# Masks written into PSUM, weights of the keys spread before they are normalised, and a rearranged tail

## The edit

The masked score is written into the score's PSUM bank by a predicated copy, and the top and the exponentials read that bank; there are two score banks (the weights of layer 1 that all users share move from PSUM to SBUF for it). The weights go to all partitions as kept exponentials, with the inverses of the sums in two more columns, and the pooled users are multiplied by the inverse at the end of a group. The spreads by PE take 32 rows of the array each instead of all 128. The last two pairs go through layer 2 in plain fp32, with no split. ACT and POOL pool seven pairs instead of twelve (POOL makes four products before the last group's inverse and three after it), DVE pools five more; layer 2's relu of pairs 8 to 15 goes from ACT to DVE. The order of the last steps changes with it.

```diff
+LAG_SCORE_HURRIED = 6
+LAG_MASKED = 5
+LAG_HIDE = 8
+LAG_EXPS = 9
 LAG_SUMS = 9
-LAG_PROBS = 10
 LAG_POOL = 13
-LAG_SCORE_HURRIED = 6
-HURRIED_LAG = {LAG_TOP: 7, LAG_SUMS: 8, LAG_PROBS: 8, LAG_POOL: 12}
+HURRIED_LAG = {LAG_HIDE: 7, LAG_EXPS: 8, LAG_SUMS: 8, LAG_POOL: 12}
 HURRIED_GROUPS = 2
-LAG_LATE_EXPS = 9
+POOLED_BY_ACT = 7
+SUMMED_BETWEEN = 2
+MADE_BEFORE = 4
+EARLY_HIDDEN2_BY_DVE = 16
+ALSO_BY_DVE = ()
...
-WARM_SCORE = 3
-WARM_SPREAD = 4
+WARM_SPREAD = 9
...
-MASK_BUFS = 2
-KEEP_BUFS = 2
+SCORE_BUFS = 2
+MASK_BUFS = 3
+MASKED_BUFS = 2
...
+    BY_ACT = range(FIRST_PAIR_BY_PE - POOLED_BY_ACT, FIRST_PAIR_BY_PE)
     POOLED_BY_DVE = [p for p in range(N_PAIRS) if p not in BY_ACT]
...
+    BEFORE_SCORES = range(FIRST_PAIR_BY_PE, FIRST_PAIR_BY_PE + 2)
+    AFTER_TOP = range(FIRST_PAIR_BY_PE + 2, GROUP_START[-1])
+    LATE_MASKED_STEP = {FIRST_BY_PE: N_PAIRS - 1, FIRST_BY_PE + 1: N_PAIRS}
+    LATE_HIDE_STEP = {FIRST_BY_PE: N_PAIRS + 2}
+    LATE_SUMS_STEP = {FIRST_BY_PE: N_PAIRS + 3}
...
+    WHOLE = (N_PAIRS - 2, N_PAIRS - 1)
+    SPLIT = [p for p in range(N_PAIRS) if p not in WHOLE]
+    HIDDEN2_BY_ACT = tuple(p for p in range(EARLY_HIDDEN2_BY_DVE, N_PAIRS)
+                           if p not in ALSO_BY_DVE)
...
-        key_weights = psum("key_weights", [P, 512])
...
+        key_weights = sb("key_weights", [P, H1])
...
+        kept = sb("kept", [P, 2, ROW])
...
+            pool.wait_ge(inverse_done, FIRST_BY_PE + 1)
+            wait_pooled(pool, BY_ACT[0] - 1)
+            for pair in BY_ACT[:MADE_BEFORE]:
+                products(pair)
+            pool.wait_ge(inverse_done, N_GROUPS)
+            for pair in BY_ACT[MADE_BEFORE:]:
+                products(pair)
...
+                for g in due(LATE_HIDE_STEP, t):
+                    exponentials(g)
+            for pair in BY_ACT[:SUMMED_BETWEEN]:
+                sum_products(pair)
+            exponentials(N_GROUPS - 1)
+            for pair in BY_ACT[SUMMED_BETWEEN:]:
...
-            def make_keep(g):
+            def find_masked(g):
                 dve.wait_ge(mask_loaded[g % MASK_BUFS], 16 * QUADRANTS * (g // MASK_BUFS + 1))
-                wait(dve, kept_done, g - KEEP_BUFS + 1)
-                nc.vector.tensor_scalar(keep[:, g % KEEP_BUFS], mask_int[:, g % MASK_BUFS], 0.0, None, ALU.is_gt
-                                        ).then_inc(keep_done, 1)
-            def make_fill(g):
-                dve.wait_ge(keep_done, g + 1)
-                wait(dve, exps_done, 2 * (g - 1))
+                wait(dve, masked_hidden, g - MASKED_BUFS + 1)
+                nc.vector.tensor_scalar(masked[:, g % MASKED_BUFS], mask_int[:, g % MASK_BUFS], 0.0, None, ALU.is_le
+                                        ).then_inc(masked_done, 1)
+            def hide_masked(g):
+                dve.wait_ge(scores_done, (GROUP_LAST[g] + 1) // QUADRANTS)
+                dve.wait_ge(masked_done, g + 1)
                 if g == 0:
                     dve.wait_ge(masked_score_ready, 1)
-                nc.vector.tensor_scalar(masked_scores[:, g % 2].rearrange("p s n -> p (s n)"), keep[:, g % KEEP_BUFS],
-                                        0.0, masked_score[:, 0:1], ALU.mult, ALU.add).then_inc(fill_done, 1)
-            def read_scores(g):
-                dve.wait_ge(scores_done, (GROUP_LAST[g] + 1) // QUADRANTS)
-                dve.wait_ge(fill_done, g + 1)
-                nc.vector.copy_predicated(masked_scores[:, g % 2].rearrange("p s n -> p (s n)"),
-                                          keep[:, g % KEEP_BUFS].bitcast(I32), score_ps[:, 0:W]
-                                          ).then_inc(scores_read, 1)
+                nc.vector.copy_predicated(score_ps[:, g % SCORE_BUFS, 0:W], masked[:, g % MASKED_BUFS].bitcast(I32),
+                                          masked_score[:, 0:1].to_broadcast([P, W])).then_inc(masked_hidden, 1)
             def find_top(g):
-                dve.wait_ge(scores_read, g + 1)
-                nc.vector.tensor_reduce(minus_top[:, g % 2], masked_scores[:, g % 2], AX_X, ALU.max, negate=True
+                dve.wait_ge(masked_hidden, g + 1)
+                scores = score_ps[:, g % SCORE_BUFS, 0:W].rearrange("p (s n) -> p s n", s=2)
+                nc.vector.tensor_reduce(minus_top[:, g % 2], scores, AX_X, ALU.max, negate=True
                                         ).then_inc(minus_top_done, 1)
             def sums(g):
-                wait(dve, probs_done, g)
+                if g >= 2:
+                    dve.wait_ge(kept_written, 16 * QUADRANTS * (g - 1))
                 for s in range(2):
                     dve.wait_ge(exps_done, 2 * g + s + 1)
                     last = nc.vector.scalar_tensor_tensor(
-                        out=kept_exps[:, s], in0=exps[:, g % 2, s], scalar=1.0, in1=keep[:, g % KEEP_BUFS, users(s)],
-                        op0=ALU.mult, op1=ALU.mult, accum_out=kept_sum[:, s:s + 1])
+                        out=kept[:, g % 2, users(s)], in0=mask_int[:, g % MASK_BUFS, users(s)], scalar=0.0,
+                        in1=exps[:, g % 2, s], op0=ALU.is_gt, op1=ALU.mult, accum_out=kept_sum[:, s:s + 1])
                 last.then_inc(kept_done, 1)
             def bound_sums(g):
@@ -600,19 +608,7 @@
             def invert(g):
                 dve.wait_ge(denominator_done, g + 1)
-                nc.vector.reciprocal(inverse[:], denominator[:]).then_inc(inverse_done, 1)
-            def make_probs(g):
-                dve.wait_ge(inverse_done, g + 1)
-                if 2 <= g < FIRST_BY_PE + 2:
-                    dve.wait_ge(probs_written, 16 * QUADRANTS * (g - 1))
-                elif g >= 2:
-                    dve.wait_ge(spread_done, GROUP_LAST[g - 2] + 1 - FIRST_PAIR_BY_PE)
-                for s in range(2):
-                    last = nc.vector.tensor_scalar(probs[:, g % 2, users(s)], kept_exps[:, s], inverse[:, s:s + 1],
-                                                   None, ALU.mult)
-                last.then_inc(probs_done, 1)
+                nc.vector.reciprocal(kept[:, g % 2, W:ROW], denominator[:]).then_inc(inverse_done, 1)
...
+            def normalise(g):
+                users_of_group = slice(2 * GROUP_START[g], 2 * GROUP_LAST[g] + 2)
+                dve.wait_ge(pooled_done, sum(p <= GROUP_LAST[g] for p in POOLED_BY_DVE))
+                if g == FIRST_BY_PE - 1:
+                    dve.wait_ge(pooled_by_act, len(BY_ACT))
+                if g == N_GROUPS - 1:
+                    dve.wait_ge(inverse_spread, 1)
+                of_group = pooled[:, users_of_group].rearrange("p (a b) -> p a b", b=2)
+                nc.vector.tensor_tensor(of_group, of_group, inverses_of(g), ALU.mult).then_inc(normalised, 1)
...
+            for pair in BEFORE_SCORES:
                 pool_keys(pair)
+            hide_masked(N_GROUPS - 1)
+            find_top(N_GROUPS - 1)
+            pool_keys(AFTER_TOP[0])
+            sums(N_GROUPS - 1)
+            bound_sums(N_GROUPS - 1)
+            invert(N_GROUPS - 1)
+            for pair in AFTER_TOP[1:]:
+                pool_keys(pair)
+            normalise(FIRST_BY_PE)
+            for pair in range(GROUP_START[-1], N_PAIRS):
+                pool_keys(pair)
+            normalise(N_GROUPS - 1)
+            normalise(FIRST_BY_PE - 1)
...
-                parts = [(w, x, h) for h in range(HALVES) for w, x in
+                parts = [(w, x[:, b], h) for h in range(HALVES) for w, x in
                          ((w2_high, hidden1_high), (w2_low, hidden1_high), (w2_high, hidden1_low))]
-                wait_low1(pe, pair)
+                if pair in WHOLE:
+                    parts = [(w2_sb, hidden1[:, pair % HIDDEN1_BUFS], h) for h in range(HALVES)]
+                    pe.wait_ge(hidden1_done, pair + 1)
+                else:
+                    wait_low1(pe, pair)
...
             def spread_by_pe(pair):
                 g = GROUP_OF[pair]
-                at = pair - GROUP_START[g]
-                row, q = at // QUADRANTS, at % QUADRANTS
-                assert row == 0
-                if at == 0:
-                    pe.wait_ge(probs_done, g + 1)
+                q = pair - GROUP_START[g]
+                last_group = g == N_GROUPS - 1
+                if q == 0:
+                    pe.wait_ge(kept_done if last_group else inverse_done, g + 1)
                 if pair == FIRST_PAIR_BY_PE:
                     pe.wait_ge(first_rows_ready, QUADRANTS)
                     pe.wait_ge(hidden1_done, N_PAIRS)
+                if pair == GROUP_START[-1]:
                     wait_hidden2(pe, N_PAIRS - 1)
-                if pair == N_PAIRS - 1:
-                    pe.wait_ge(scores_read, N_GROUPS)
-                nc.tensor.matmul(late_banks[pair - FIRST_PAIR_BY_PE][:, 0:W], first_rows[:, q],
-                                 probs[:, g % 2], start=True, stop=True
+                    pe.wait_ge(exps_done, 2 * N_GROUPS)
+                n = W if last_group else ROW
+                rows = slice(QUADRANT * q, QUADRANT * (q + 1))
```

(167 more changed lines are left out.)

41 lines of the change are left out of this document (13 added, 28 removed).

## What the kernel has to compute

```python
att_in = concatenate([q, keys, q - keys, q * keys], axis=-1)     # 1024 users x 200 keys x 512
h = relu(att_in @ W1 + b1)                                       # 256 wide
h = relu(h @ W2 + b2)                                            # 128 wide
scores = (h @ W3 + b3)[..., 0]                                   # 1024 x 200
scores = where(mask > 0, scores, -10000.0)
probs = softmax(scores, axis=-1) * (mask > 0)
denom = probs.sum(axis=-1, keepdims=True)
probs = where(denom > 0, probs / maximum(denom, 1e-12), 0)
user_interest = einsum('bn,bnd->bd', probs, keys)                # 1024 x 128
```

## The kernel as it stood

| | before |
|---|---|
| median of 3 runs | 203.98 us (202.84 to 205.7) |
| the profiled execution, its own time | 203.27 us |
| the profiled execution, its span (slowest core) | 201.5 us |
| PE busy | 189.5 us (94%) |
| DVE busy | 182.6 us (91%) |
| ACT busy | 177.6 us (88%) |
| POOL busy | 13.6 us (7%) |

### Its profile

One profiled execution on the slowest core, in us unless ns is written; L12 is line 12 of the kernel. 1 busy time (PEld: TensorE's weight loads), 2 busy tenths in 40 slices (PEclk: granted clock), 3 DMA queues, 4 the chain that ended last, 5 costly groups with the idle time before them and its releaser, 6 DMA issues.

```text
span 201.5 us, 3743 instructions; the slowest of 8 cores (198.1 to 201.5 us)
## 1 busy us (share of the span) xinstructions
PE 189.5 (94%) x1078; PEld 169.5 (84%) x1078; DVE 182.6 (91%) x529; ACT 177.6 (88%) x462; POOL 13.6 (7%) x17
## 2 busy tenths in 40 slices
PE   7599999999999999999999999999999999998583
PEld 6599998989898989898998989887989798976341
DVE  0569999998779998999999998999999999999996
ACT  2159997989999999989998999979999999997672
POOL 1000000000000000000000000000021003002930
PEclk9999999999999999999999999999999999999998
DMA  5679999995380007400460019100830470008300
GB/s 136 171 237 323 318 349 335 336 349 212 31 261 39 5 3 163 167 3 2 72 262 0 2 14 272 49 0 3 180 153 0 60 271 1 2 3 211 129 0 4
DMA packets 7892, 25.80 MB, mean 128 GB/s; under 512 B 1480, under 2 KB 2240, under 8 KB 7872
## 3 DMA queue, kind: packets, MB, share of 16 engines
q1 hardware_dynamic: 7728, 25.36, 41.4%
q10 hardware_dynamic: 144, 0.20, 0.6%
HBM read 25.40 MB, written 0.16 MB: 127 GB/s over the span
## 4 chain that ended last, share of the span: by engine, by line
DVE 50%; PE 19%; DMA 17%; issue 10%; ACT 2%; SPq 1%; DVEq 0%; ACTq 0%
DVE user_weights L525 14%; DVE hidden_low L542 13%; DMA spread<-probs_dram 11%; PE layer_ps L708 11%; DVE spread L627 10%; PE layer_ps L726 6%; DVE kept_exps L589 3%; DMA first_sb<-first 3%; DMA probs_dram<-probs 2%; DVE probs L613 2%; DVE layer_ps L627 2%; DVE masked_scores L574 2%; SPq L346 1%; PE layer_ps L694 1%; ACT exps L460 1%
## 5 line engine op out<-in xcount | busy, mean ns | idle before, releaser
L708 PE MATMUL layer_ps<-keys,user_weights 128*128 128x200 f32 x512 | 100.1, 340 | 0.1
L428 ACT ACTIVATE hidden<-layer_ps,biases 128x200 f32<-128x200 f32 x256 | 93.5, 509 | 5.8 <-PE layer_ps L708 5.6
L708 PEld LDWEIGHTS layer_ps<-keys,user_weights 128*128 128x128 f32 x512 | 89.1, 193 | 9.7 <-issue 9.0
L542 DVE TENSOR_TENSOR hidden_low<-hidden,hidden_high 128x800 fp32r<-128x800 f32 x64 | 63.3, 988 | 2.5 <-ACT hidden_high L437 2.5
L437 ACT CAST hidden_high<-hidden 128x800 fp32r<-128x800 f32 x62 | 59.2, 956 | 0.4
L525 DVE SCALAR_TENSOR_TENSOR user_weights<-first_sb,key_weights 128x256 f32<-128x256 f32 x128 | 55.5, 477 | 0.4 <-PE layer_ps L708 0.3
L726 PE MATMUL layer_ps<-hidden_high,w_high 128*128 128x400 f32 x128 | 53.0, 414 | 1.0 <-DVE hidden_low L542 0.9
L726 PE MATMUL layer_ps<-hidden_low,w_high 128*128 128x400 f32 x128 | 44.1, 345 | 0.0
L726 PE MATMUL layer_ps<-hidden_high,w_low 128*128 128x400 f32 x128 | 44.1, 344 | 0.0
L443 ACT ACTIVATE hidden<-layer_ps,second_sb 128x400 f32<-128x400 f32 x56 | 38.8, 695 | 1.1 <-PE layer_ps L726 1.0
L627 DVE SCALAR_TENSOR_TENSOR spread<-keys,spread 128x200 f32<-128x200 f32 x88 | 30.0, 379 | 3.3 <-DMA spread<-probs_dram 3.3
(11 more groups left out here) (45 smaller groups left out, 78.0 us busy)
## 6 DMA issues: line engine op xcount, KB each, us to landing
keys<-keys_t SPq DMA_DIRECT2D x15, 800.0 KB, 19.5
spread<-probs_dram SPq DMA_DIRECT2D x28, 400.0 KB, 6.2
keys<-keys_t SPq DMA_DIRECT2D x3, 200.0 KB, 7.4
first_sb<-first SPq DMA_DIRECT2D x1, 576.0 KB, 6.5
mask_int<-mask SPq DMA_DIRECT2D x28, 3.1 KB
probs_dram<-probs SPq DMA_DIRECT2D x28, 3.1 KB
keys<-keys_t ACTq DMA_DIRECT2D x1, 200.0 KB, 6.7
second_sb<-second SPq DMA_DIRECT2D x1, 129.5 KB, 6.5
```

The source lines that it names most:

```text
L428: last = nc.scalar.activation(hidden1[:, b, h, users(s)], layer1_ps[:, ps, h, users(s)], ACT.Relu, bias=biases[:, h, user:user + 1])
L542: nc.vector.tensor_tensor(hidden1_low[:, b], hidden1[:, pair % HIDDEN1_BUFS], hidden1_high[:, b].bitcast(F32), ALU.subtract).then_inc(low1 ...
L708: last = nc.tensor.matmul(layer1_ps[:, ps, h, users(s)], user_weights[:, b, s, h * P:(h + 1) * P], keys[:, pair, users(s)], start=True, st ...
```

## Timing with the edit

Run time went down by 3.4%.

The kernel after takes 197.18 us against 203.98 us (medians of five runs each): a ratio of 0.9664, 95% interval 0.9615 to 0.9712, so 6.8 us less. The profiled execution took 197.07 us, and the span of its slowest core is 195.3 us (201.5 before). Executions in which a die ran at a lower granted clock, one of the kernel after's five (226.02 us) and several of the experiments', are left out of the ratios and of the times of the experiments.

The account below looks back on a forecast made before the run. The prediction took PE to bound the steady part and DVE the tail; 3.5 us (last score), 0.56 (normalising) and 1.3 (pooling) less, about 1.0 back, made 4.4 us less: 199.6 us, range 196.8 to 203.0.

Parts of the forecast that it names:

- In the steady part PE is the bound: Steady part: PE is busy in all 40 us of the window, so work taken from DVE and ACT counts nothing.
- The softmax of the last group but one moves ahead of the end of layer 2: Tail: after the change, DVE runs that softmax while PE is still at layer 2.
- The last score then sets the pace: Tail: the last score comes at 187.2 us instead of being read at 190.75, so 3.5 us less.
- late at 190.75: Tail, before: DVE read the last scores at 190.75 us, being still at the softmax of the group before.
- Plain fp32 products for the last two pairs: End of layer 2: two plain products should cost about the same, up to 1.35 us each, without a split wait.
- The normalising of 0.56 us leaves the chain: Tail: the last group's normalising no longer stands in the chain, 0.56 us less.
- pooling behind the last sums falls from seven pairs to five: End of the tail: about five pairs at 0.65 us instead of seven, 1.3 us less.
- small products and waits give 1.0 back: End of the tail: three small normalising products and the wait for POOL and ACT sums add about 1.0 us.
- The rival: Steady part: DVE gets 8.3 us more work and PE waits, ending near 208 us; slower by over 2%: 0.06.

## Review

### Why the prediction held, and where its sum was too small

The main cause of the measured 6.8 us: before, GpSimd's multiplications of the spread weights with the keys ran under VectorE's last softmax work and stretched it. With these products alone cut away, the kernel before took 199.2 to 199.9 us, where with them it took 202.6 to 205.5 in the same series, and the stretch from the last score product to VectorE's last instruction fell from 12.49 to 8.67 us. With them cut away on both sides the gap between the kernels is 2.64 us instead of 6.46 (from the first layer 2 product to VectorE's last instruction, means of 8 cores). The 3.8 us between the two gaps are what the change gained from GpSimd's products.

How it gained them is shown in part. With the seven products put into one batch again, the stretch behind the last score rose by 1.14 us and the time by 0.9: that is what holding three of them back until the last group's inverse is worth. The larger rest, some 2.7 us, is read from the traces and not tested alone. After, GpSimd's first batch waits for the inverse of the last group but one, so that group's softmax runs ahead of it on every core, at 0.37 us for each of its kept exponentials; before, that softmax ran under the products. No run separates this order from the five products fewer.

Step by step:

- *In the steady part PE is the bound, and work taken from VectorE there is worth nothing.* Nearly so: from the first layer 2 to the end of the last layer 1 it takes 161.30 us after against 161.85 before. The 0.55 us are not even over the cores: before, three of them took 162.3 to 162.6 us, the others 161.5, and those three are among the four on which VectorE's pooling waited for spreads to land (1.8 to 3.3 us in all between 20 and 178 us). After, every core takes 161.3. No run tests this by itself.
- *The softmax of the last group but one moves ahead of the end of layer 2.* It did: VectorE makes its kept exponentials at 181.95 us, where PE is still at the last two pairs.
- *The last score then sets the pace, at 187.2 us, 3.5 less than the 190.75 at which its scores were read.* This is the term that was mis-sized. The sum was built on the slowest core of the kernel before, which starts layer 2 at 16.92 us. From there, with the stretches of the kernel after (161.30 us to the end of layer 1, 7.72 to the end of the last score), the last score ends at 185.9, so 1.3 more was to be had. Of that, 1.0 is the steady part, which took 162.32 us on that core before and was put at nothing; the rest lies in PE's last products. Nor was the last score quite what set the pace: after, VectorE read it 0.47 us after its end on every core, as it was still pooling two pairs of the group before.
- *Why VectorE was late at 190.75.* The prediction took the long softmax for order, work that stood in the way, and did not ask why it was long. It was a collision: 4.74 us from its first kept exponentials to the reading of the last scores (185.93 to 190.67), where the same instructions without GpSimd's products take 1.86 (185.29 to 187.15). In the kernel before, the last scores were read 2.9 to 4.4 us after they were done; with the products cut away, 0.06 us. So the delay that the new order was credited with removing came from GpSimd: the old order alone, without those products, is already some 4 us faster. That the new order also ends the collision is luck as far as the prediction goes, which does not name it.
- *Plain fp32 products for the last two pairs cost PE about the same and save a wait for the split.* They cost PE more, 2.85 us for the two pairs against 2.43 with the split put back, and the last layer 2 ended no sooner. With the split put back the kernel took 198.67 us: what the plain products are worth, 1.3 to 1.5 us, is by the rows VectorE's freed time ahead of the softmax of the last group but one.
- *The normalising of 0.56 us leaves the chain, pooling behind the last sums falls from seven pairs to five, and small products and waits give 1.0 back.* About right: 8.0 us were forecast from the last score to VectorE's end (199.6 as it was, less 4.4, less 187.2), and 7.6 were measured. Without GpSimd's products the two kernels differ there by 8.67 - 7.22 = 1.45 us; how that divides among the steps was not run, only read from the rows.
- *The rival, VectorE overloaded by eight relus and five pooled pairs, 208 us.* It did not come: PE was busy in all of the 40 us from 60 to 100, and every core's steady part was the shorter.

So 199.6 us stood in place of 197.18, with 4.4 us forecast and 6.8 measured: the direction, the place and the new order were read rightly, the last score was put 1.3 us too late, and the collision was overlooked.

### What to carry to other kernels

When an instruction in the tail takes two or three times what the same instruction takes in the steady part, look first at what the neighbouring engine runs in that moment: VectorE's wait for GpSimd stands here inside its busy time, not in its idle time. GpSimd's work was better released by a semaphore that marks the end of VectorE's two-operand SBUF work than by the arrival of its own data; holding back three products in this way was worth 0.9 us. And a costlier instruction (plain fp32 on PE for the last two pairs, 2.85 us against 2.43) can still be worth it, if it frees another engine of work that stands ahead of the chain (here two subtractions of 0.99 us each on VectorE).

### What the runs showed of the hardware

A product on VectorE with both inputs in SBUF was held up by GpSimd's product even when it was tiny: the bound of the sums, two columns, took 0.87 us under GpSimd's products, in the kernel before and in the kernel after with its seven products in one batch, and 0.15 to 0.19 without. What reads PSUM beside SBUF was not touched: a pooling product against a PSUM bank took 0.41 us in the middle of GpSimd's batch and 0.41 in the runs without products, and the predicated copy of PSUM scores 0.60 against 0.61. GpSimd paid too: eight products took 8.57 us under VectorE's softmax (1.07 each), three 2.73 us under pooling from PSUM (0.91 each).

The Trainium skill, in "SBUF — State Buffer", section "Who interferes with whom", says that VectorE and GpSimd share one pair of SBUF ports, that a VectorE instruction with two SBUF inputs contends with a GpSimd instruction that reads SBUF while one with at most one SBUF input, outside the two-port modes, does not, and that the loser blocks for the whole instruction. By that rule the kept exponentials (0.37 to 1.19 us) and the bound of the sums are held and the pooling from PSUM is not, and the trace agrees. The normalising product has one SBUF tensor input and was held all the same (1.86 us for two against 0.56). The same section of the Trainium skill names this operation among those that can enter a two-port mode; the hold in the trace fits that, though the trace does not show the mode.

The four spreads of the last group but one, on 32 rows of PE's array each, took 0.96 us for eight pieces, where eight pieces on 128 rows had taken 2.95 us in the kernel before. The chain of waits of the slowest core passes through them in neither kernel. But after the change they stand ahead of the last score in PE's order, and what they would cost there at the old price was not run.
